# Block numbers read 28 at a time, and a landmark part in another order

**Profiler page.** How to read it: one execution, slowest core, us unless ns; L and a number is a source line. 1 busy time by engine, 2 the same in 40 slices (tenths; PEclk the granted TensorE clock), 3 DMA queues, 4 the chain that set the end, 5 groups by cost and what they waited for, 6 DMA issues and landing times.

```text
span 2140.1 us, 34094 instructions
## 1 busy us (share of the span) xinstructions
PE 2027.1 (95%) x12526; PEld 1893.6 (88%) x12526; DVE 1289.4 (60%) x2391; ACT 702.3 (33%) x1011; POOL 977.4 (46%) x893
## 2 busy tenths in 40 slices
PE   6999999867799999999999999999999999999997
PEld 5777677326799999999999999999999999999995
DVE  5786665654555655555665655556556555555565
ACT  2113333431333333333333333333333333333342
POOL 2555554740444434444444445444444444444444
PEclk9999999558899999999999999999999999999999
DMA  4456775670122111211122111211121111211121
GB/s 150 144 189 233 245 247 158 188 263 21 68 75 91 67 63 63 82 63 63 63 85 80 66 63 63 82 63 63 63 99 66 66 63 65 79 63 63 49 85 43
DMA packets 51063, 208.65 MB, mean 97 GB/s; under 512 B 6172, under 2 KB 10300, under 8 KB 35778
## 3 DMA queue, kind: packets, MB, share of 16 engines
q1 hardware_dynamic: 37730, 164.42, 21.1%
q0 software_dynamic: 13280, 43.53, 6.7%
HBM read 184.83 MB, written 23.09 MB: 97 GB/s over the span
## 4 chain that ended last, share of the span: by engine, by line
PE 80%; DVE 5%; POOL 5%; DMA 4%; issue 3%; ACT 2%; SPq 0%; DVEq 0%; POOLq 0%; ACTq 0%
PE ps L1168 23%; PE ps L1170 23%; PE ps L1169 23%; PE ps L1370 5%; PE ps L1423 3%; POOL tile_val L490 3%; DMA msg<-h_table,row_i 2%; POOL msg L507 2%; PE ps L1241 1%; ACT wr_h L580 1%; PE ps L1242 1%; DVE wr_l L766 1%; DMA wr_raw<-in_w_rel_t 1%; DVE msg_l L766 1%; DMA w_raw<-in_w 0%
## 5 line engine op out<-in xcount | busy, mean ns | idle before, releaser
L1168 PE MATMUL ps<-z_h,w_h 128*128 128x314 f32 x2048 | 641.0, 313 | 3.8 <-DVE acc L1025 3.8
L1170 PE MATMUL ps<-z_h,w_l 128*128 128x314 f32 x2048 | 630.0, 308 | 0.0
L1169 PE MATMUL ps<-z_l,w_h 128*128 128x314 f32 x2048 | 627.6, 306 | 0.0
L515 POOL TENSOR_TENSOR w_l<-w_raw,w_h 128x512 fp32r<-128x512 f32 x256 | 335.1, 1337 | 224.3 <-ACT w_h L580 220.2
L1168 PEld LDWEIGHTS ps<-z_h,w_h 128*128 128x128 f32 x2048 | 386.3, 189 | 5.8 <-DVE acc L1025 3.9
L1169 PEld LDWEIGHTS ps<-z_l,w_h 128*128 128x128 f32 x2048 | 387.2, 189 | 0.2
L1170 PEld LDWEIGHTS ps<-z_h,w_l 128*128 128x128 f32 x2048 | 385.8, 188 | 0.0
L542 POOL TENSOR_TENSOR prob<-prob,srec 125x400 f32<-125x400 f32 x160 | 136.8, 855 | 486.1 <-DVE srec L1048 486.1
L1025 DVE TENSOR_TENSOR acc<-acc,ps 128x314 f32<-128x314 f32 x512 | 239.3, 478 | 124.5 <-PE ps L1170 124.4
L675 ACT ACTIVATE prob<-prob 125x400 f32<-125x400 f32 x160 | 86.0, 537 | 528.0 <-DVE prob L1044 528.0
L559 POOL TENSOR_TENSOR zacc<-zacc,zsq 128x628 f32<-128x628 f32 x128 | 197.6, 1544 | 134.5 <-ACT zsq L700 134.5
(11 more groups left out here) (225 smaller groups left out, 3474.1 us busy)
## 6 DMA issues: line engine op xcount, KB each, us to landing
w_raw<-in_wz_w SPq DMA_DIRECT2D x64, 1024.0 KB, 4.8
wq_raw<-in_wq_t SPq DMA_DIRECT2D x32, 1024.0 KB, 6.7
h_table<-hout SPq DMA_DIRECT2D x80, 250.0 KB
wr_raw<-in_w_rel_t SPq DMA_DIRECT2D x17, 1024.0 KB, 9.9
brow<-bqk_rows SPq DMA_DIRECT2D x32, 195.3 KB
wkv<-in_w_kv SPq DMA_DIRECT2D x4, 1024.0 KB
brel<-in_b_rel SPq DMA_DIRECT2D x16, 250.0 KB
msg<-h_table,row_i POOLq DMA_INDIRECT x166, 5.7
```

What stands on the lines that cost most here:

```text
L515: pool.tensor_tensor(w1_l[f][:, h, :], w1_raw[:, h, :], w1_h[f][:, h, :].bitcast(F32), ALU.subtract).then_inc(S["w1_lo"], 1)
L1168: pe.matmul(dst, lh, rh, start=start, stop=False)
L1169: pe.matmul(dst, lh, rl, start=False, stop=False)
L1170: return pe.matmul(dst, ll, rh, start=False, stop=stop)
```

**Old kernel.**

| | before |
|---|---|
| median of 3 runs | 2145.01 us (2142.06 to 2145.45) |
| the profiled execution's own time | 2141.84 us |
| its span in the profile | 2140.1 us |
| PE (TensorE) busy | 2027.1 us, 95% |
| DVE (VectorE) busy | 1289.4 us, 60% |
| POOL (GpSimd) busy | 977.4 us, 46% |
| ACT (ScalarE) busy | 702.3 us, 33% |
| stretch 0 to 370 us: PE busy | about 330 us |
| stretch 370 to 480 us: PE busy, granted clock | 82.9 us, 0.50 to 0.70 |
| stretch 480 to 560 us: PE busy, granted clock | 57.6 us, 0.72 to 0.96 |
| stretch 600 to 700 us: PE busy, granted clock | 100.0 us, 1.00 |

**Task.**

```python
def _L0_gnn_ref(input, heads, tails, rel, W_self, b_self, W_rel, b_rel):   # N=625, E=10000 edges, D=512, R=8
    h_self = input @ W_self.T + b_self
    H_all = jnp.einsum('rod,nd->rno', W_rel, input) + b_rel[:, None, :]
    msg_to_heads = H_all[rel, tails]
    msg_to_tails = H_all[rel + R, heads]
    agg = segment_sum(msg_to_heads, heads, N) + segment_sum(msg_to_tails, tails, N)
    return relu(h_self + agg)

def _L0_ffn_ref(x, ...):                       # G=8 groups, H=16 heads, 128 wide, L=100 landmarks, FF=512
    xn = _l2norm(x, d) * gamma_norm
    q = (xn @ Wq_w + Wq_b).reshape(b, s, G, H, DQK)
    kv = xn @ Wkv_w + Wkv_b                    # k, v = its two halves
    w = silu(k @ aw1_w + aw1_b) @ aw2_w + aw2_b
    w = (softmax(w, -1) / s + softmax(w, -2) / L) / 2
    kc = einsum('bsd,bsl->bld', k, w);  vc = einsum('bsd,bsl->bld', v, w)
    att = softmax(einsum('bsghd,blgd->bghsl', q, kc) * DQK ** -0.5)
    z = einsum('bghsl,blgd->bsghd', att, vc).reshape(b, s, G * H * DV)
    h1 = silu(_l2norm(z) * wz_g1 @ wz_w1 + wz_b1)
    return silu(_l2norm(h1) * wz_g2 @ wz_w2 + wz_b2)

x = x + _L0_gnn_ref(_layernorm(x), src, dst, edge_type_8, ...)
x = x + _L0_ffn_ref(_layernorm(x)[None], ...)[0]
```

**Patch.** The changes are these. The block numbers are read 28 at a time and not 8 (`RL`). The one-hot buffers of the sort are four and not three (`SK`), and they are made two table blocks ahead and not one. The last 16 tiles of the first direction are all put at the last table block, and VectorE splits the last 8 of them after it. The load of `wkv` waits until the high parts of all messages are made, and that of `bvb` has a semaphore of its own. `gamma` is multiplied into `a1` and into the queries' `p`, and not into the activations, so `xg` goes. `wt` is evicted in one instruction. The value product, its bias and its splits move from the landmark part into the first unit. In the first unit the first split of `w1` is placed before the third softmax ends on ScalarE and between the normalisations on GpSimd. The semaphore `lm_done` goes.

```diff
-SK = 3
+SK = 4
...
-    SORT_AT = [2 * NB + 1 + q * (6 * NB - 1) // SQ for q in range(SQ)]
-    FIRST_AT = R * NB + 4
-    TILES_AT = [FIRST_AT + t * (R2 * NB - FIRST_AT) // MD for t in range(MD)]
-
-    RL = 8
+    SORT_AT = [2 * NB + 3 + q * (6 * NB - 3) // SQ for q in range(SQ)]
+    FIRST_AT, LAST_AT = R * NB + 5, R2 * NB - 1
+    PARKED = MD - 2 * MR
+    TILES_AT = [FIRST_AT + t * (LAST_AT - FIRST_AT) // PARKED if t < PARKED else LAST_AT for t in range(MD)]
+
+    RL = 28
...
@@ SyncE
-        sp.wait_ge(S["seg_mm"], 2 * MD - MR)
+        sp.wait_ge(S["msg_hi"], 2 * MD)
         for kb in range(KB):
             sp.dma_start(wkv[:, kb, :], w_kv[:, kb, :]).then_inc(S["kv_in"], 16)
...
-        sp.wait_ge(S["lm_done"], 1)
         load_brow(0)
...
@@ GpSimd, unit_step
+            if first(v):
+                normalise(0)
+                normalise(1)
+                unit_cols()
+                normalise(2)
+                split_w1(v, 0, range(0, 2))
+                normalise(3)
+                split_w1(v, 0, range(2, HU))
+                normalise(4)
...
@@ ScalarE
         def hi_a1():
-            act.wait_ge(S["a1_mm"], 1)
-            hi(a1_h[:, :, :], ps[:, 7, 0:KB * L].rearrange("p (k l) -> p k l", k=KB), "a1_hi")
+            act.wait_ge(S["a1_ready"], 1)
+            hi(a1_h[:, :, :], a1[:, :, :], "a1_hi")
...
         for b in range(NB):
-            act.wait_ge(S["xg_ready"], b + 1)
-            hi(xn_h[:, :, b * RB:(b + 1) * RB], xg[:, b % 2, :, :], "xn_hi")
+            act.wait_ge(S["rows_t"], NB + b + 1)
+            hi(xn_h[:, :, b * RB:(b + 1) * RB], ps[:, b, 0:KB * RB].rearrange("p (k n) -> p k n", k=KB), "xn_hi")
...
-            hi(p_h[:, kb, :], p_bank(v, kb), "p_hi")
+            nc.scalar.activation(p_h[:, kb, :], p_bank(v, kb), ACT.Copy, scale=colc[:, C_GAMMA + kb:C_GAMMA + kb + 1])\
+                .then_inc(S["p_hi"], 1)
...
@@ unit_step
             exp(1)
+            if first(v):
+                act.wait_ge(S["vf_ready"], 1)
+                hi(vc_h[:, :, :], vf[:, :, :], "vc_hi")
             hi_att(0)
             exp(2)
             hi_att(1)
+            if first(v):
+                act.wait_ge(S["vc_lo"], 1)
+                act.wait_ge(S["bq_saved"], 16)
+                split_w1(v, 0)
             exp(3)
...
@@ VectorE
                 for q in range(SQ):
-                    if SORT_AT[q] == n + 1:
+                    if SORT_AT[q] == n + 2:
                         hots(q)
-                for t in range(MD):
+                for t in range(MD - MR):
                     if TILES_AT[t] == n:
                         split_msg(t)
                 drain(n)
...
-        for t in range(MD, 2 * MD):
+        for t in range(MD - MR, 2 * MD):
             if t == MD + MR:
+                scale_a1()
+            if t == MD + MR + 2:
                 lo_a1()
             split_msg(t)
...
-        for b in range(NB + 1):
-            if b < NB:
-                dve.wait_ge(S["rows_t"], NB + b + 1)
...
-                dve.tensor_tensor(xg[:, b % 2, :, :], ps[:, b, 0:KB * RB].rearrange("p (k n) -> p k n", k=KB),
-                                  gam, ALU.mult).then_inc(S["xg_ready"], 1)
...
-            lo(p_l[:, kb, :], p_bank(v, kb), p_h[:, kb, :], "p_lo")
+            dve.scalar_tensor_tensor(out=p_l[:, kb, :], in0=p_bank(v, kb),
+                                     scalar=colc[:, C_GAMMA + kb:C_GAMMA + kb + 1], in1=p_h[:, kb, :].bitcast(F32),
+                                     op0=ALU.mult, op1=ALU.subtract).then_inc(S["p_lo"], 1)
...
@@ unit_step
             softmax(1)
+            if first(v):
+                values_full()
             add(1)
             add(2)
             lo_att(0)
+            if first(v):
+                values_low()
             softmax(2)
...
@@ TensorE; value_weights is the value product that stood behind the keys
             scores(0)
+            if first(v):
+                value_weights(0)
             h1(0)
             scores(1)
+            if first(v):
+                value_weights(1)
             h1(1)
```

More of the change, by code:

```diff
@@ L121, in build_layer @@
     rowc = graph.put("rowc", [L, 2])
+    a1 = graph.put("a1", [128, KB, L])
     a1_h = graph.put("a1_h", [128, KB, L], F32R)
@@ L177, in build_layer @@
     lane_hot = early.put("lane_hot", [EP, SK, SB, MP], F32R)
-    tile_hot = early.put("tile_hot", [EP, SK, SB, MC])
+    tile_hot = Shelf(msg_at).put("tile_hot", [EP, SK, SB, MC])
+    assert SK * SB * MC <= (2 * NB + 1) * MT
     tile_val = early.put("tile_val", [EP, SK, SB, 2, MC], F32R)
@@ L187, in build_layer @@
     lm = Shelf(msg_at)
-    xg = lm.put("xg", [128, 2, KB, RB])
     hid = lm.put("hid", [L, SPAD])
-    wt = lm.put("wt", [L, N])
+    wt = lm.put("wt", [L, SPAD])
     wt2 = lm.put("wt2", [L, N])
@@ L220, in build_layer @@
     brow = att.put("brow", [RB, UC])
+    assert lm.at <= brow_at
     znorm_rest = att.put("znorm_rest", [128, SPAD - UC])
@@ L252, in build_layer @@
         "edges_in", "cols_in", "consts", "pad_zero", "dve", "ln_var", "ln_sd", "rows_ready", "rows_t", "xn_hi",
-        "xn_lo", "xg_ready", "wr_hi", "wr_lo", "table_mm", "hout_ready", "edge_cols", "blocks_ready",
+        "xn_lo", "a1_ready", "wr_hi", "wr_lo", "table_mm", "hout_ready", "edge_cols", "blocks_ready",
         "val_step", "vals_ready", "cs_mm", "cs_ready", "rank_mm", "hots_ready", "vals_hot", "sort_mm", "unpacked",
         "bself_in", "bself_hi", "bself_lo", "hot_ready", "msg_hi", "msg_lo", "seg_mm", "agg_mm", "x1_ready", "x1_saved",
-        "lm_in", "kv_in", "a1_mm", "a1_hi", "a1_lo", "c1_ready", "hid_mm", "hid_ready", "wt_mm", "wt_ready",
+        "lm_in", "kv_in", "bv_in", "a1_mm", "a1_hi", "a1_lo", "c1_ready", "hid_mm", "hid_ready", "wt_mm", "wt_ready",
         "wt2_max", "wt2_exp", "wt2_ready", "wt_t", "w_sh", "w_exp", "w_ready", "lm_mm", "lm_ev", "ct_ready",
         "kc_mm", "kf_ready", "vc_mm", "vf_ready", "vc_hi", "vc_lo", "bq_mm", "bq_ready",
-        "bq_saved", "lm_done", "w1_in", "w1_hi", "w1_lo", "brow_in", "p_mm", "p_hi",
+        "bq_saved", "w1_in", "w1_hi", "w1_lo", "brow_in", "p_mm", "p_hi",
         "p_lo", "score_mm", "biased", "max_ready", "shifted", "exp_ready", "sum_ready", "rec_ready", "prob_ready",
@@ L368, in _ @@
         sp.wait_ge(S["agg_mm"], NB)
-        sp.dma_start(bvb[:, :], b_v.to_broadcast([L, G * DK])).then_inc(S["kv_in"], 16)
+        sp.dma_start(bvb[:, :], b_v.to_broadcast([L, G * DK])).then_inc(S["bv_in"], 16)
         sp.wait_ge(S["x1_ready"], NB)
@@ L516, in split_w1 @@
                                    ALU.subtract).then_inc(S["w1_lo"], 1)
-        pool.wait_ge(S["lm_done"], 1)
-        pool.wait_ge(S["bq_saved"], 16)
+        pool.wait_ge(S["agg_mm"], NB)
+        pool.memset(acc[:, :, :], 0.0).then_inc(S["acc_zero"], 1)
+        pool.memset(zacc[:, :], 0.0).then_inc(S["z_acc"], 1)
+        pool.wait_ge(S["lm_mm"], 1)
         pool.wait_ge(S["x1_saved"], 16)
@@ L522, in _, with unit_cols @@
             pool.memset(a[:, :, N:SPAD].bitcast(F32), 0.0).then_inc(S["pad_zero"], 1)
-        pool.memset(acc[:, :, :], 0.0).then_inc(S["acc_zero"], 1)
-        pool.memset(zacc[:, :], 0.0).then_inc(S["z_acc"], 1)
         def unit_step(v, k):
             g = v // UG
[L529 to L537, removed]
+            def unit_cols():
+                if not first(v):
+                    pool.wait_ge(S["z_mm"], HU * v)
+                    pool.wait_ge(S["z_hi"], HU * v)
+                    pool.wait_ge(S["z_lo"], HU * v)
+                if first(v):
+                    pool.wait_ge(S["vc_lo"], 1)
+                pool.tensor_copy(vcu_h[:, :], vc_h[:, bass.ds(g, 1), :].rearrange("p a d -> p (a d)").bitcast(F32))\
+                    .then_inc(S["unit_cols"], 1)
+                pool.tensor_copy(vcu_l[:, :], vc_l[:, bass.ds(g, 1), :].rearrange("p a d -> p (a d)").bitcast(F32))\
+                    .then_inc(S["unit_cols"], 1)
+                pool.tensor_copy(g1u[:, :], colc[:, bass.ds(C_G1 + v * HU, HU)]).then_inc(S["unit_cols"], 1)
             def normalise(j):
@@ L543, in normalise @@
                     .then_inc(S["prob_ready"], 1)
-            normalise(0)
-            if not first(v):
+            if first(v):
[7 more added lines that the diff above has]
+                normalise(4)
+            else:
+                unit_cols()
+                normalise(0)
                 split_w1(v - 1, 1, range(0, 3))
-            normalise(1)
-            if not first(v):
+                normalise(1)
                 split_w1(v - 1, 1, range(3, 4))
[L551 to L554, removed]
+                normalise(2)
+                normalise(3)
+                normalise(4)
+                split_w1(v, 0, range(HU))
             for h in range(HU):
@@ L642, in _ @@
         act.wait_ge(S["wt2_max"], 1)
-        nc.scalar.activation(wt2[:, :], wt[:, :], ACT.Exp, bias=wtc[:, 0:1], accum_out=wtc[:, 1:2])\
+        nc.scalar.activation(wt2[:, :], wt[:, 0:N], ACT.Exp, bias=wtc[:, 0:1], accum_out=wtc[:, 1:2])\
```

(72 more changed lines are left out.)

**Effect.** New time over old: 0.9936, so faster.

The change makes the kernel faster. The median of 20 runs is 2130.38 us (2126.48 to 2142.86), against 2145.66 us (2142.06 to 2154.61, 20 runs) for the kernel before. The ratio is 0.9936, with a 95% interval from 0.9925 to 0.9946. On 2145.66 us that is 13.7 us less, from 11.6 to 16.1; the plain difference of the two medians is 15.3 us, and of the profiled executions' spans 11.5.

A forecast was written before the change was run, and what follows sets the result against it. PE is busy over most of the span, so time can only move in the graph part, landmark part and first unit, where the chain of waits leaves PE. 5 + 7.5 + 2 + 3.5 + 4 = 22 us, 2145 to 2123, range 2109 to 2137.

The forecast's parts named there:

- Two terms of the sum: Second direction of the graph part about 5 us earlier; first w1 split during the softmax in the first unit, minus 4.
- 7.5 for it: End of the graph part: last gather took 12.04 us against 3.70 as weight loads start; load waits for splits, minus 7.5.
- start 5 us earlier: Graph part: one-hot products two blocks ahead remove about 5 of PE's 8.3 us wait, so the second direction runs earlier.
- one or two more by reading more block numbers at once: Table part: reading block numbers 28 at a time may save one or two us more.
- That zero: Parking sixteen tiles at the last table block frees the table's store sooner, but PE waits for splits; counted nothing.
- The first split of `w1` during the softmax: First unit: takes 4.96 us of POOL work off the way to the first sum of squares, minus 4.
- `gamma` off the activations: Landmark part: the gamma product on DVE goes, 0.60 us for the first, five in all, minus 2.
- The value product out of the way of the bias rows: Landmark part to first unit: 5.88 us load starts 7 earlier, 3 to 4 come back; counted 3.5 us.

**Why the prediction was right and where it was wrong.**

The prediction was 2123 us; it counted 22 us of gain. The kernel took 2130.38 us, and by the ratio the gain is 13.7 us. The direction and the range held. Two terms of the sum, 9 us together, did not reach the time: one was earned and spent again, the other was never there.

The main cause of the gain is that the loads of the next weights no longer run beside the last gathers of the graph part. With that one line put back the kernel took 2137.51 us against 2130.38, 7.1 us more, the last gather took 10.8 us from issue to the split and not 4.2, and in the profiled execution the graph part ended 5.4 us later, as late as before the change. The prediction had 7.5 for it, from a last gather of 12.04 us against 3.70 just before: right in mechanism, and in size near the upper of the two figures.

The second direction of the graph part was to start 5 us earlier, since PE would wait less for the one-hot products, and one or two more by reading more block numbers at once. Putting the last 16 tiles of the first direction at the last table block (parking them) was counted with nothing. That zero is the first step that failed. The forecast gain was there: with the parking undone the last table block left PSUM 6.9 us earlier than before the change, the key weights started 6.9 us earlier, and the 17th gather of the second direction came 6.1 us earlier (364.15 against 370.27). With parking the key weights were 0.9 us later than before the change and that gather 1.4. The kernel without parking took 2123.76 us, 6.6 us less than the kernel after by the medians, and 8.6 us less up to the end of the graph part in the profiled execution.

What parking does is this. TensorE finished the last table block 16.5 us earlier than before the change (328.12 against 344.65): the waits for the one-hot products fell by 5.7 us, and 14 tiles, two matmuls each at 0.23 us, about 6.4 us, now come behind that block. The rest wasn't tried alone. The block left PSUM only 12.8 us earlier, since VectorE first split eight of the parked tiles. Then PE had to wait for the other splits, and these for their gathers, which could only be issued as the parked splits freed buffers. In the 14.3 us of that stretch PE was busy for 8.91, at a granted clock of 0.79, and only then came the product before the key weights. Without parking this product follows the last table block at once, 14.70 us without a gap at 1.00. What parking buys, an earlier first gather, is of no use, since the ring of buffers is full after 16 gathers: GpSimd then stood for 11.80 us, until the key weights were done and the sums behind them freed a buffer. The gain for the larger reads did not show: with reads of 8 again the kernel took 2130.42 us against 2130.38.

The first split of `w1` during the softmax was to save 4 us, because 4.96 us of GpSimd work stood in the chain before the first sum of squares. That is the second step that failed. With the split put back in its old place the span was 2128.8 us against 2128.6, and the way from the first softmax of the first unit to that of the second took 43.10 us against 42.85. (By the medians that kernel was 2.0 us slower, 2132.37 against 2130.38, a difference that its 6 runs can't tell from nothing.) A row of the chain is not a price: before the change ScalarE waited only 1.09 us for GpSimd behind those 5 us. With them gone, the second product of the attention with the values waited for the splits of the next unit's `p`, which end nearly as late. And the work, once moved under the softmax, slowed VectorE there: one subtraction took 1.57 us and not 0.57.

`gamma` off the activations was counted with 2 us and brought more: with it put back alone the kernel was 3.7 us slower by the medians, 3.6 us from the first eviction of the sums to the hidden activation (20.74 us against 17.13), and 2.8 us up to the second unit. Only the size was off. In each of the five blocks the multiplication stood on VectorE between the low parts, so a block took 1.40 us and not 0.83, and VectorE worked through these without a pause.

The value product out of the way of the bias rows was counted with 3.5 us: 7 earlier, 3 to 4 back. With the value product back in its old place alone the kernel was 3.5 us slower by the medians, and 3.3 us from the first eviction of the sums to the second unit (102.47 us against 99.14). Counted from that eviction, the move brought the first softmax 7.4 us earlier and 4.1 of it were given back by the third. That is right in mechanism and size.

So three parts carry the gain. By the medians they are 7.1 us for the loads, 3.7 for `gamma` and 3.5 for the value product, 14.3 us; by the profiled executions 5.4, 2.8 and 3.3, together 11.5 of 11.5 us, an agreement that is partly luck, since the end of the graph part varied by 3.3 us between kernels that are nearly alike up to there, and since parts put back one at a time need not add up. The rest is about nothing in sum: what the earlier one-hot products of the sort earned, the parked tiles spent. The parts that were not tried alone (the fourth one-hot buffer, making the one-hot products two blocks ahead, the single eviction of `wt`) aren't separated.

**What to carry to other kernels.**

Start a large load when the last small transfer that somebody waits for has landed, if its user is tens of us away: here one wait was half of the gain. Before work is deferred to let another engine start early, look for the next limit of that engine (here a ring of 8 buffers whose release stood behind 8 us of other matmuls), and for what the deferred work will wait for in its new place (here gathers that only its own splits could set off). An item of the chain of waits is worth its length only if nothing else ends just behind it; read what the waiting instruction would wait for next.

**What the runs showed of the hardware.**

The subtraction of the maximum on VectorE takes 0.57 us. In the fourth softmax of the first unit it took 1.57 in the kernel after, while GpSimd split `w1`:

```profile
543.33 2.86 POOL L517 TENSOR_TENSOR w_l<-w_raw,w_h 128x512 fp32r<-128x512 f32 x2 [0.60 <-ACT w_h L595]
...
543.48 1.57 DVE L1068 TENSOR_TENSOR prob<-prob,smax 125x400 f32<-125x400 f32 x1
```

In the run with the split in its old place the same instruction took 0.57 us again, and in the fifth softmax of the kernel after, under the second pair of GpSimd instructions, it took 0.91. The Trainium skill, page "SBUF — State Buffer", section "Who interferes with whom", states that a VectorE instruction with two inputs in SBUF contends with a GpSimd instruction that reads SBUF. By that rule the trace agrees: `prob` and `smax` are both in SBUF, the subtraction started 0.15 us after the first of the two GpSimd instructions (1.43 us each), and ended 0.29 us after it.

Reading block numbers from SBUF into registers for TensorE, 22 times or 6 times in all, made no difference that can be seen: the spans are 2128.7 and 2128.6 us, and from 180 to 325 us all of TensorE's listed waits were for splits, 12.9 us with reads of 8 and 12.6 with reads of 28.

Gathers are slowed as a whole by large loads on another queue: with the six loads of 1 MB under way ACT started on the last four message tiles 2.1 to 2.8 us apart, and 4.7 us after the tile before them; without the loads the last three starts were 1.9 and 1.2 us apart.
